# Moving the sides to ScalarE's queue, a shifted pitch for the copies, another order at the start, and one more split pair

## What was changed

The copies get a pitch of 41,472 bytes in place of 40,960. The sides are issued by ScalarE, after its reading of layer 0 of the tile after (`take_z0(k + 1)`), three tiles ahead, in place of SyncE, at the start of a tile, two tiles ahead. At the start, VectorE and ScalarE take the sides of tile 1 after layer 1 of tile 0, and the store and repeat of tile 1 are issued after three of tile 0's five spreads. TensorE waits for the two parts of the pair products one by one. The eighth pair of layer 1 goes from W to D.

```diff
@@ -19,9 +19,11 @@
 PAIR_ROWS = BLOCKS * OWN_ROWS
 L0_TAIL = (BLOCKS - 1) * OWN_ROWS
 REPEATS = 3
+PAIR_PIECES = (0, 4)
 COPIES = 16
 SCRATCH_ROWS = OWN_ROWS + REPEATS * FIELDS
 CHUNKS = 20
+COPY_PITCH = CHUNKS * COLS + 128
 PAIRS = CHUNKS // 2
 QUAD = 4
 QUADS = CHUNKS // QUAD
@@ -29,7 +31,7 @@
 GATHERS = OWN_ROWS * SAMPLES // GATHER
 GATHERED_RING = 4
 
-KINDS = {1: "PDPDPDPWWW", 2: "WPDPWPDPDP"}
+KINDS = {1: "PDPDPDPDWW", 2: "WPDPWPDPDP"}
 LAG = 3
 VECTOR_LAG = 2
 ALL = [(la, j) for la in (1, 2) for j in range(PAIRS)]
@@ -125,7 +127,7 @@
 
         x0t = nc.dram_tensor("x0t", (TILES, SCRATCH_ROWS * SAMPLES, DIM), f32, kind="Internal").ap()
 
-        x0c = nc.dram_tensor("x0c", (TILES, COPIES, QUADS, QUAD * COLS), f32, kind="Internal").ap()
+        x0c = nc.dram_tensor("x0c", (TILES, COPIES, COPY_PITCH), f32, kind="Internal").ap()
 
         s_ids = sem("ids_loaded")
         s_index = sem("index_ready")
@@ -181,6 +183,9 @@
                 return passing_ps[:, slot(PASSING, PASSING_RING, k, (la, j)), :, :]
             return kept[:, slot(KEPT, KEPT_RING, k, (la, j)), :, :]
 
+        def rows_of(k, first, end):
+            return x0t[k, first * SAMPLES:end * SAMPLES, :].rearrange("r d -> (r d)")
+
         def high_of(k, la, j):
             return high[:, slot(SPLIT, HIGH_RING, k, (la, j)), :, :]
 
@@ -195,9 +200,6 @@
 
         @block.sync
         def _(sp):
-            def rows_of(k, first, end):
-                return x0t[k, first * SAMPLES:end * SAMPLES, :].rearrange("r d -> (r d)")
-
             def store(k):
 
                 n = k % GATHERED_RING
@@ -218,19 +220,7 @@
                 for a in range(2):
                     start = rows_of(k, QUAD * a, SCRATCH_ROWS)
                     quads = bass.AP(start.tensor, start.offset, [[0, COPIES // 2], [2 * QUAD * COLS, QUADS], [1, QUAD * COLS]])
-                    sp.dma_start(x0c[k, COPIES // 2 * a:COPIES // 2 * (a + 1), :, :], quads).then_inc(s_copied[k % 4], 16)
-
-            def sides(k):
-
-                sp.wait_ge(s_repeated, 16 * (k + 1))
-                if k >= 2:
-                    sp.wait_ge(s_mm[0], k - 1)
-                for n in range(BLOCKS):
-                    part = slice(OWN_ROWS * n, OWN_ROWS * (n + 1))
-                    sp.dma_start(left_sb[part, k % 2, :], rows_of(k, 0, OWN_ROWS).rearrange("(h c) -> h c", c=COLS)).then_inc(s_sides[k % 2], 16)
-                start = rows_of(k, 0, SCRATCH_ROWS)
-                windows = bass.AP(start.tensor, start.offset, [[COLS, 128], [BLOCKS * COLS, SPREAD], [1, COLS]])
-                sp.dma_start(right_sb[:, k % 2, :, :], windows).then_inc(s_sides[k % 2], 16)
+                    sp.dma_start(x0c[k, COPIES // 2 * a:COPIES // 2 * (a + 1), 0:CHUNKS * COLS], quads).then_inc(s_copied[k % 4], 16)
 
             def spread(k, q):
 
@@ -238,7 +228,7 @@
                     sp.wait_ge(s_prod[2], PAIRS * (k - 1) + 2 * q + 2)
                 if q == 0:
                     sp.wait_ge(s_copied[k % 4], 2 * 16 * (k // 4 + 1))
-                copies = x0c[k, :, q, :].unsqueeze(1)
+                copies = x0c[k, :, QUAD * COLS * q:QUAD * COLS * (q + 1)].unsqueeze(1)
                 sp.dma_start(x0_rows[:, QUAD * q:QUAD * (q + 1), :].rearrange("p c s -> p (c s)"),
                              copies.broadcast_to([COPIES, 128 // COPIES, QUAD * COLS])).then_inc(s_x0[q], 16)
 
@@ -255,14 +245,14 @@
             store(0)
             repeat(0)
             copy(0)
-            sides(0)
             sp.wait_ge(s_w0_ready, 1)
-            for q in range(QUADS):
+            for q in (0, 1, 2):
                 spread(0, q)
             store(1)
             repeat(1)
+            for q in (3, 4):
+                spread(0, q)
             copy(1)
-            sides(1)
             sp.dma_start(top1_sb[0:HALF, 0, :], w_top1[HALF:SIZE, :]).then_inc(s_top, 16)
             sp.dma_start(top1_sb[HALF:SIZE, 0, :], w_top1[0:HALF, :]).then_inc(s_top, 16)
             sp.dma_start(top1_sb[:, 1, :], w_top1[SIZE:2 * SIZE, :]).then_inc(s_top, 16)
@@ -273,8 +263,6 @@
             repeat(2)
             copy(2)
             for k in range(TILES):
-                if k + 2 < TILES:
-                    sides(k + 2)
                 if k + 3 < TILES:
                     store(k + 3)
                     repeat(k + 3)
@@ -332,12 +320,13 @@
 
                 if k >= TILES:
                     return
-                pe.wait_ge(s_prod[0], 2 * (k + 1))
                 if k >= 2:
                     pe.wait_ge(s_z[2], k - 1)
                 z = bank("xk", k)
                 for c in range(SPREAD):
                     rows = PAIR_ROWS if c < SPREAD - 1 else L0_TAIL
+                    if c in PAIR_PIECES:
+                        pe.wait_ge(s_prod[0], 2 * k + PAIR_PIECES.index(c) + 1)
                     last = nc.tensor.matmul(z, w0_sb[0:rows, c, :], right_sb[0:rows, k % 2, c, :],
                                             start=(c == 0), stop=(c == SPREAD - 1))
                 last.then_inc(s_mm[0], 1)
@@ -505,7 +494,7 @@
                 if k >= TILES:
                     return
                 dve.wait_ge(s_left, k + 1)
-                for a, b in ((0, 4), (4, SPREAD)):
+                for a, b in zip(PAIR_PIECES, (*PAIR_PIECES[1:], SPREAD)):
                     right = right_sb[0:PAIR_ROWS, k % 2, a:b, :]
                     nc.vector.tensor_tensor(right, right, spare_ps[0:PAIR_ROWS, :, :].broadcast_to([PAIR_ROWS, b - a, COLS]),
                                             ALU.mult).then_inc(s_prod[0], 1)
@@ -542,10 +531,11 @@
                 nc.vector.tensor_tensor(w_low[la][:, :, :].rearrange("p c s -> p (c s)"), split_stage[la],
                                         w_high[la][:, :, :].rearrange("p c s -> p (c s)").bitcast(f32), ALU.subtract).then_inc(s_w_low, 1)
             pair_products(0)
-            pair_products(1)
             dve.wait_ge(s_w_low, 2)
             for k in range(TILES):
                 layer(k, 1)
+                if k == 0:
+                    pair_products(1)
                 pair_products(k + 2)
                 if k > 0:
                     sums(k - 1)
@@ -555,6 +545,20 @@
 
         @block.scalar
         def _(act):
+            def sides(k):
+
+                if k >= TILES:
+                    return
+                act.wait_ge(s_repeated, 16 * (k + 1))
+                if k >= 2:
+                    act.wait_ge(s_mm[0], k - 1)
+                for n in range(BLOCKS):
+                    part = slice(OWN_ROWS * n, OWN_ROWS * (n + 1))
+                    act.dma_start(left_sb[part, k % 2, :], rows_of(k, 0, OWN_ROWS).rearrange("(h c) -> h c", c=COLS)).then_inc(s_sides[k % 2], 16)
+                start = rows_of(k, 0, SCRATCH_ROWS)
+                windows = bass.AP(start.tensor, start.offset, [[COLS, 128], [BLOCKS * COLS, SPREAD], [1, COLS]])
+                act.dma_start(right_sb[:, k % 2, :, :], windows).then_inc(s_sides[k % 2], 16)
+
             def take_left(k):
 
                 if k >= TILES:
@@ -640,6 +644,9 @@
                     round_high(k, 1, j)
                     if j == 4:
                         take_z2(k - 1)
+                if k == 0:
+                    sides(2)
+                    take_left(1)
                 take_left(k + 2)
                 take_z1(k)
                 for j in range(PAIRS):
@@ -648,6 +655,7 @@
                         for b in ended:
                             mlp_relu1(b, 0)
                         take_z0(k + 1)
+                        sides(k + 3)
                     for b in ended:
                         if j == 5:
                             mlp_relu1(b, 1)
@@ -659,10 +667,11 @@
             act.wait_ge(s_wsplit, 2 * 16)
             for la in (1, 2):
                 nc.scalar.activation(w_high[la][:, :, :].rearrange("p c s -> p (c s)"), split_stage[la], ACT.Copy).then_inc(s_w_high, 1)
+            sides(0)
             take_left(0)
-            take_left(1)
             act.wait_ge(s_columns, 16)
             take_z0(0)
+            sides(1)
             for k in range(TILES):
                 period(k)
             take_z2(TILES - 1)
```

## The program it belongs to

```python
e = jnp.stack([tbl_f[ids[:, f]] for f in range(39)], axis=1)      # 1024 x 39 x 16
x0 = xk = e
for idx, (W, b) in enumerate(params):                             # W: 39 x (39|64|64) x 128
    z = jnp.einsum('bhd,bkd,hks->bsd', x0, xk, W) + b[None, :, None]
    z = jax.nn.relu(z)
    if idx != n_layers - 1:
        half = z.shape[1] // 2
        xk = z[:, :half, :]
        direct.append(z[:, half:, :])
    else:
        direct.append(z)
logit = jnp.sum(jnp.concatenate(direct, axis=1), axis=-1)
h = jnp.concatenate([logit, dense_ctx], axis=1)
h = jnp.maximum(h @ W_top1 + b_top1, 0.0)
h = jnp.maximum(h @ W_top2 + b_top2, 0.0)
y = h @ W_top3
```

## The kernel as it stood

| what | value |
|---|---|
| time, median of 3 runs | 1445.98 us |
| profiled execution: its time, its span | 1452.6 us, 1450.8 us |
| TensorE busy (matmul), VectorE, ScalarE, GpSimd | 1294.5, 1122.0, 678.0, 999.7 us |
| granted TensorE clock, mean | 0.955 |
| DMA: moved, mean rate | 274.06 MB, 189 GB/s |
| HBM read, written | 270.58 MB, 31.26 MB |
| share of the chain that ended last: DMA `right_sb<-x0t` | 22% |
| TensorE busy from 40 to 60 us, from 60 to 80 us | 8.61 us (14 matmul instructions), 0 |
| VectorE's wait for the left side in PSUM: longest of 28 | 34.8 us |

### One profiled run, no edit

One profiled execution on the slowest core, in us unless ns is written; L12 is line 12 of the kernel. 1 busy time (PEld: TensorE's weight loads), 2 busy tenths in 40 slices (PEclk: granted clock), 3 DMA queues, 4 the chain that ended last, 5 costly groups with the idle time before them and its releaser, 6 DMA issues.

```text
span 1450.8 us, 12596 instructions
## 1 busy us (share of the span) xinstructions
PE 1294.5 (89%) x4188; PEld 787.8 (54%) x4188; DVE 1122.0 (77%) x964; ACT 678.0 (47%) x774; POOL 999.7 (69%) x612
## 2 busy tenths in 40 slices
PE   0279999999999999999999999999999999999998
PEld 0046555655556555555655555555655665555556
DVE  1178898888886988888895987798888688878881
ACT  1044555544455554445553544554543455545542
POOL 6447877777786777778875777876777677654551
PEclk9779999999999999999999999999999999999998
DMA  7858888877888688889888588887788788776640
GB/s 207 216 165 216 211 209 191 199 198 196 196 218 207 148 198 201 200 208 220 218 189 201 154 202 206 208 196 192 198 203 200 194 192 189 197 196 173 140 102 1
DMA packets 79234, 274.06 MB, mean 189 GB/s; under 512 B 11055, under 2 KB 21039, under 8 KB 56000
## 3 DMA queue, kind: packets, MB, share of 16 engines
q1 hardware_dynamic: 68928, 270.61, 75.3%
q0 software_dynamic: 10240, 2.64, 1.7%
HBM read 270.58 MB, written 31.26 MB: 208 GB/s over the span
## 4 chain that ended last, share of the span: by engine, by line
PE 29%; DMA 27%; DVE 20%; POOL 10%; issue 9%; ACT 3%; SPq 2%; ACTq 0%; DVEq 0%; POOLq 0%
DMA right_sb<-x0t 22%; DVE kept L490 10%; PE z_ps L362 7%; POOL low L311 5%; PE z_ps L370 5%; PE z_ps L384 5%; POOL gathered L300 4%; PE z_ps L371 4%; DVE passing_ps L490 4%; PE z_ps L341 4%; DVE low L500 3%; DMA x_rows<-x0c 2%; ACT high L576 2%; DVE right_sb L510 2%; DMA x0t<-gathered 1%
## 5 line engine op out<-in xcount | busy, mean ns | idle before, releaser
L311 POOL TENSOR_TENSOR low<-kept,high 128x1024 fp32r<-128x1024 f32 x288 | 690.4, 2399 | 370.9 <-ACT high L576 342.1
L490 DVE TENSOR_TENSOR kept<-x_rows,z_ps 128x1024 f32<-128x1024 f32 x448 | 534.8, 1213 | 66.0 <-DMA x_rows<-x0c 33.8
L370 PE MATMUL z_ps<-high,w_high 128*128 128x512 f32 x960 | 423.5, 441 | 56.0 <-ACT high L576 55.4
L576 ACT ACTIVATE high<-kept 128x1024 fp32r<-128x1024 f32 x288 | 305.2, 1060 | 319.7 <-DVE kept L490 183.2
L384 PE MATMUL z_ps<-low,w_high 128*128 128x512 f32 x960 | 364.8, 460 | 48.0 <-POOL low L311 48.0
L371 PE MATMUL z_ps<-high,w_low 128*128 128x512 f32 x960 | 391.1, 407 | 0.0
L300 POOL DMA_INDIRECT gathered<-in_table,index_sb x320 | 309.2, 966 | 63.9 <-issue 49.2
L362 PE MATMUL z_ps<-kept,w_whole 128*128 128x512 f32 (+1 forms) x640 | 309.0, 600 | 5.0 <-DVE kept L490 5.0
L500 DVE TENSOR_TENSOR low<-passing_ps,high 128x1024 fp32r<-128x1024 f32 x192 | 233.8, 1218 | 90.4 <-ACT high L576 46.0
L370 PEld LDWEIGHTS z_ps<-high,w_high 128*128 128x128 f32 x960 | 189.7, 198 | 166.5 <-issue 72.7
L384 PEld LDWEIGHTS z_ps<-low,w_high 128*128 128x128 f32 x960 | 181.4, 196 | 178.8 <-issue 92.5
(11 more groups left out here) (22 smaller groups left out, 152.5 us busy)
## 6 DMA issues: line engine op xcount, KB each, us to landing
x_rows<-x0c SPq DMA_DIRECT2D x160, 1024.0 KB, 11.8
right_sb<-x0t SPq DMA_DIRECT2D x32, 1792.0 KB
x0c<-x0t SPq DMA_DIRECT2D x64, 320.0 KB
left_sb<-x0t SPq DMA_DIRECT2D x96, 80.0 KB
x0t<-x0t SPq DMA_DIRECT2D x32, 234.0 KB, 3.0
gathered<-in_table,index_sb POOLq DMA_INDIRECT x320, 8.3
x0t<-gathered SPq DMA_DIRECT2D x32, 80.0 KB
kept<-in_w_split SPq DMA_DIRECT2D x1, 1024.0 KB, 10.5
```

Of the source, the lines that this page charges most:

```text
L311: nc.gpsimd.tensor_tensor(low_of(k, la, j), product_of(k, la, j), high_of(k, la, j).bitcast(f32), ALU.subtract).then_inc(s_low_gpsimd[la], 1)
L370: nc.tensor.matmul(z, w_high[la][0:p, 2 * i + n, :], moving, start=(j == 0 and n == 0), stop=False)
L490: nc.vector.tensor_tensor(product_of(k, la, j), x0_rows[:, 2 * j:2 * j + 2, :], xk, ALU.mult).then_inc(s_prod[la], 1)
L576: nc.scalar.activation(high_of(k, la, j), product_of(k, la, j), ACT.Copy).then_inc(s_high[la], 1)
```

## A guess before measuring

No engine being full, waits between TensorE, VectorE and the DMA engines were taken to set the tile's pace, about 41 us. 1446 - 15 (start) - 80 (sides) + 30 (split pair) + 5 (rows) = 1386 us, range 1345 to 1430.

## Measured

The edit cost 0.83% of the run time.

The changed kernel took 1457.03 us, median of 4 runs (1456.23 to 1458.76), against 1445.9 us before (1442.22 to 1451.37): a ratio of 1.0083, 95% interval 1.0048 to 1.0118. It is slower, and outside the predicted range of 1345 to 1430 us.

A forecast was written before the change was run, and what follows sets the result against it.

The forecast's parts named there:

- Most of VectorE's wait for the sides ends: Each tile's layer 0 sides: issued from ScalarE halfway through layer 2, some 10 us earlier, saving 2.5 us a tile, 80 us.
- no unit is full: Middle stretch: TensorE's records cover 94%, VectorE's 81%, DMA engines' 80%, so waits between them set the tile's pace, about 41 us.
- The sides share the DMA engines with the spreads: Each tile's transfers: sides beside spreads, ScalarE issuing four transfers a tile; VectorE may wait for rows, 5 us lost.
- The split pair costs 30 us net: Layer 1's eighth pair: one more VectorE subtraction of 1.218 us, 39 us; TensorE saves 10 us; 30 us net lost.
- The start gives 15 us: Before the even loop: layer 1 of tile 0 ahead of tile 1's pair products saves 15 of 20 us in view.
- The pitch does nothing: The copies' other pitch was counted as nothing in the sum.
- The strongest way to a slower kernel: VectorE's path: extra 1.2 us and spreads delayed by early sides, sides' wait being slack; about 1465 us; slower 0.06.

## Looking back

### Why the prediction was wrong

**The main cause.** Issuing the sides from ScalarE made the kernel slower. The sides are the left and right operands of layer 0, loaded once a tile; the spreads are the five transfers of 1 MB that bring the rows which VectorE's products of layers 1 and 2 read. With this as the only change the kernel before took 1463.07 us, 1.35% over before; with the sides issued by SyncE again and all else of the change kept, it took 1434.62 us, 0.54% under before, where the changed kernel is 0.83% over. A tile goes round in a loop: VectorE's ten products of layer 1 need the five spreads, its pair products behind them need the sides, and the next tile's first spread waits until the pair products and two products of layer 2 are done. ScalarE starts the sides 7.3 us sooner in this loop, in a stretch in which the DMA engines have nothing free. The windows view of the kernel before, columns: us, busy time of TensorE, weight loads, VectorE, ScalarE, GpSimd, granted clock, DMA share, GB/s:

```profile
737.00:740.00 3.00, 3.00 (x14) 2.36 (x13) 3.00 (x3) 2.67 (x4) 2.82 (x3) 1.00 0.98 221
740.00:743.00 3.00, 3.00 (x12) 1.89 (x11) 3.00 (x4) 2.74 (x4) 2.82 (x3) 1.00 1.03 229
...
758.00:761.00 3.00, 3.00 (x10) 2.36 (x9) 0.83 (x2) 1.77 (x2) 2.82 (x3) 0.58 1.00 195
761.00:764.00 3.00, 3.00 (x13) 2.13 (x12) 2.49 (x3) 0.00 (x0) 2.84 (x2) 1.00 1.05 336
764.00:767.00 3.00, 3.00 (x10) 1.48 (x9) 0.40 (x1) 0.00 (x0) 2.82 (x3) 1.00 0.68 236
767.00:770.00 3.00, 3.00 (x10) 1.31 (x9) 2.35 (x2) 0.60 (x1) 0.77 (x1) 1.00 0.44 102
```

and of the changed kernel:

```profile
734.00:737.00 3.00, 3.00 (x9) 1.32 (x8) 3.00 (x3) 0.81 (x1) 0.00 (x0) 1.00 0.00 0
737.00:740.00 3.00, 3.00 (x10) 1.66 (x9) 3.00 (x4) 2.79 (x4) 2.53 (x2) 1.00 0.85 197
740.00:743.00 3.00, 3.00 (x12) 2.07 (x11) 3.00 (x4) 1.92 (x4) 2.99 (x2) 1.00 0.99 227
743.00:746.00 3.00, 3.00 (x13) 2.21 (x12) 3.00 (x3) 3.00 (x4) 2.83 (x3) 1.00 1.01 221
...
764.00:767.00 3.00, 2.56 (x12) 1.67 (x10) 0.64 (x1) 0.57 (x1) 2.83 (x3) 1.00 0.96 257
767.00:770.00 3.00, 1.66 (x5) 0.87 (x5) 2.94 (x3) 0.27 (x1) 2.84 (x2) 1.00 0.50 171
```

In both kernels the DMA share is about 1.0 from shortly after the first spread to shortly before the sides' landing, some 30 us of a period of about 42 us, and falls to 0.5 and at times to 0 in the rest, when no spread may be issued because the one buffer of rows is still being read. The mean of 0.80 over many periods hides this. Inside the full stretch an earlier issue only changes the order: the sides land 33.7 us after the first spread (33.4 us before), the fifth spread at 30.8 us (27.4 us before). The Trainium skill's page "DMA: Bandwidth & Descriptors", section "Issuing engines are not separate DMA queues", says that transfers started from ScalarE, SyncE or GpSimd run on the same 16 DMA engines and interleave, and that a second issuing engine saves only the time to issue; the trace agrees, by these landings.

Point by point:

- *Most of VectorE's wait for the sides ends with an issue some 10 us earlier, worth 2.5 us a tile, 80 us.* This step failed. The issue came 7.3 us earlier, and the wait did end as forecast: from tile 3 on it fell from 87.3 us to 9.3 us. But it was not worth any time. It was read as a wait for a late issue, and it was one for a full set of DMA engines: VectorE's wait for spread rows rose from 33.8 us to 141.8 us, and the mean period grew from 42.17 to 42.48 us (the forecast had put it at about 41 us). That no unit is full was read from means over whole periods; the DMA engines were full in just the stretch that the wait closes.
- *The sides share the DMA engines with the spreads, and VectorE may wait for rows: 5 us.* Mis-sized: it was taken as a small side effect, and it cancelled the whole term above. The fifth spread landed 3.4 us later after the first, and VectorE waited 108.0 us more for rows.
- *The split pair costs 30 us net, VectorE being nearer the limit.* Wrong. With the pair whole again, all else changed, the kernel took 1453.96 us, 1.0088 of before beside 1.0083. VectorE waits for transfers anyway before it may start the pair products: in the kernel with the sides on SyncE again, the added subtraction ends 2.2 us before they can start.
- *The start gives 15 us.* The mechanism held, the size did not. The first product of tile 0 moved from 81.00 us to 61.35 us, but layer 2 of tile 0 then stood behind the pair products of tiles 1 and 2. VectorE's timeline of the changed kernel:

```profile
61.35 1.22 DVE L479 TENSOR_TENSOR kept<-x_rows,z_ps 128x1024 f32<-128x1024 f32 x1 [8.59 <-ACT z_ps L583]
...
83.28 3.95 DVE L499 TENSOR_TENSOR right_sb<-right_sb,spare_ps 120x2048 f32<-120x2048 f32 x2 [6.01 <-ACT spare_ps L569]
93.02 3.95 DVE L499 TENSOR_TENSOR right_sb<-right_sb,spare_ps 120x2048 f32<-120x2048 f32 x2 [5.78 <-ACT spare_ps L569]
96.89 2.34 DVE L479 TENSOR_TENSOR kept<-x_rows,z_ps 128x1024 f32<-128x1024 f32 x2
```

  These pair products, at 83.28 and 93.02 us, had waited 6.01 and 5.78 us for the left side that ScalarE copies. Both waits come from the store of tile 2, which now took 19.91 us (57.90 to 77.81 us) where it had taken 10.1 us. The right side of tile 2 could be issued only at 82.16 us, and ScalarE, which takes its work in order, copied the left side of tile 1, loaded by 77.63 us, only after that issue, at 82.65 us. Of 20 us, 5.6 us were left when tile 1's spreads began.
- *The pitch does nothing.* Held: with the old pitch the changed kernel took 1460.87 us beside 1457.03 us, with overlapping intervals, and the first spread landed within 0.05 us.
- *The strongest way to a slower kernel: the spreads delayed by early sides and VectorE's extra subtraction both fall on its path, about 1465 us.* The first half came, and the second was not needed for it. A slower kernel had been given a chance of 0.06, which was too small: the same forecast calls the DMA engines full at the start, and did not ask whether they are full in the part of each tile in which VectorE waits.

That the transfers hold the loop was shown by taking bytes away. With the sides on SyncE and three of the seven windows of the right side not loaded (stale products are contracted in their place), the sides landed 2.4 us sooner and the kernel took 1399.05 us in place of 1434.62 us. With the sides on ScalarE the same saving gave 1440.19 us in place of 1457.03 us, because the fifth spread still came as late. By the traces, the changed kernel lost 9.3 us by its longer periods and won 5.6 us at the start. Where the sides alone were moved, 7.9 us went by longer periods and 5.1 us at the start, where ScalarE issued the right side of tile 2 at 96.10 us, behind its roundings for tile 0, and SyncE had issued it at 84.71 us; that second part belongs to the place of the issue in ScalarE's program and not to the shared engines.

### What to carry to other kernels

Before a transfer is issued earlier or from another engine, look at the DMA share in windows of a few microseconds between the old and the new time of issue: where it is about 1.0, as here, expect that only the order of the landings changes, and that what is moved ahead pushes back what was needed first. A wait that ends is time won only if no other wait grows in its place. A long wait for a transfer tells which came last, not that it was issued late. And work added to an engine just ahead of a wait that it makes once a loop costs nothing until the wait is used up.

### What the runs showed of the hardware

- While two queues with transfers of different packet sizes were under way together, they finished equally many packets: 181 GB/s of 8 KB packets beside 46 GB/s of 2 KB packets, 22.1 and 22.5 packets a microsecond. The sum, 227 GB/s, is that of the 8 KB packets alone (222 GB/s), while the same 2 KB packets alone ran at 365 GB/s. The small packets lost the most by company. The two kinds of transfer also differ in what they read, so that the rates alone are not put down to the packet size.
- A DMA share of about 1.0 is not one rate: it went with 221 GB/s while spreads were read and with 336 GB/s while sides were (the kernel before, 737 to 740 and 761 to 764 us).
- In a stretch with the DMA engines' share at about 1.0, an issue earlier by 7.3 us moved a 2 MB load's landing by 0.3 us, the wrong way.
- A pitch of 41,472 bytes in place of 40,960 between 16 copies in HBM changed no landing by over 0.3 us.
